# A mixture-of-experts kernel: when the pad rows of the dispatch table are written, and how the down weights are loaded

### What is the reference?

```python
x = x + attention(layernorm(x), ctx, ctx)          # x: (64, 64, 256), ctx: (64, 64, 64)
h = layernorm(x).reshape(4096, 256)
probs = softmax(h @ gate_w)                        # 32 experts
w, sel = top_k(probs, 8);  w = w / sum(w)
# every expert e takes the tokens that chose it (at most 2048):
y_e = (silu(h_e @ w_gate[e]) * (h_e @ w_up[e])) @ w_down[e]     # 256 -> 96 -> 256
out = x + scatter_add(w_e * y_e)                   # over the 8 experts of each token
```

### What was edited?

The pad writes no longer wait for the scatters. They wait for the first step of `tiles_known`, which is the write of the pads' places, and SyncE waits for the scatters behind its pad writes, before the row loads. The down weights are loaded one expert a frame behind that expert's gate and up weights, in 32 loads instead of 8. The amounts of data are the same.

```diff
-WG = 4
...
-        NGRP = NX // WG
-        WEIGHTS = 2 * NX + NGRP
+        WEIGHTS = 3 * NX
...
                     sp.dma_start(w_gu[:, :, bass.ds(e.n * (2 * I) + I * m, I)],
                                  w[bass.ds(e.n, 1), :, :].rearrange("o (c p) i -> p (o c) i", p=P)
                                  ).then_inc(weights_in, 16)
+                sp.dma_start(w_dn[:, bass.ds(e.n * E, E)],
+                             w_down[bass.ds(e.n, 1), :, :].rearrange("o i h -> i (o h)")).then_inc(weights_in, 16)
...
             sp.wait_ge(pool_ready, 3)
-            for g in range(NGRP):
-                wide = slice(WG * E * g, WG * E * (g + 1))
-                sp.dma_start(w_dn[:, wide].rearrange("i (e h) -> i e h", h=E),
-                             w_down[WG * g:WG * g + WG, :, :].rearrange("e i h -> i e h")).then_inc(weights_in, 16)
             sp.dma_start(table[NULL:NULL + P, :], pad_row[:, :]).then_inc(null_out, 16)
             run_frames(sp, frame, 2, 0, 1, 29, NT)
 
-            sp.wait_ge(tiles_known, 4)
-            for k in range(4):
-                sp.wait_ge(sent[k], 16 * K * (NT // 4))
+            sp.wait_ge(tiles_known, 1)
             with sp.Fori(0, NX // 16) as e:
                 ats = load_values(nc, mybir.EngineType.SP, pad_at[0:1, bass.ds(e * 8, 8)], NULL - P)
                 for at in ats:
                     sp.dma_start(table[bass.ds(at, P), :], pad_row[:, :]).then_inc(pads_out, 16)
+            sp.wait_ge(tiles_known, 5)
+            for k in range(4):
+                sp.wait_ge(sent[k], 16 * K * (NT // 4))
             sp.wait_ge(pads_out, 16 * NX)
             sp.wait_ge(null_out, 16)
             sp.wait_ge(routed, 2)
...
-            for k in range(4):
-                act.wait_ge(sent[k], 16 * K * (NT // 4))
-            act.wait_ge(tiles_known, 4)
+            act.wait_ge(tiles_known, 1)
             with act.Fori(NX // 16, NX // 8) as e:
                 ats = load_values(nc, mybir.EngineType.Activation, pad_at[0:1, bass.ds(e * 8, 8)], NULL - P)
                 for at in ats:
```

### What does the profiler show before the change?

The page is one execution under the profiler, slowest core; times in us unless marked ns, Lnnn a source line. Parts: engine busy times, 40 slices in busy tenths (PEclk is TensorE's granted clock), DMA queues, the critical chain, the costliest instruction groups (busy, mean ns, idle before and its releaser), DMA issues.

```text
span 1018.4 us, 25234 instructions
## 1 busy us (share of the span) xinstructions
PE 767.9 (75%) x6318; PEld 706.2 (69%) x6319; DVE 592.3 (58%) x2350; ACT 519.6 (51%) x1155; POOL 606.3 (60%) x618
## 2 busy tenths in 40 slices
PE   4998888788788887510799999999999999970000
PEld 4987877677778876410699999898989899960000
DVE  4677778887777778330344435444444444427996
ACT  5666666667776675100455555555555555540000
POOL 1016667677766677670266666666666666662553
PEclk9997689999987799555799999999999999985555
DMA  6636667766676686338566656666666665619996
GB/s 153 212 108 217 227 211 244 245 232 227 228 230 223 210 271 223 102 120 204 152 194 197 194 182 194 181 203 188 187 192 197 183 199 180 195 45 396 423 422 243
DMA packets 142202, 214.70 MB, mean 211 GB/s; under 512 B 48674, under 2 KB 105260, under 8 KB 138032
## 3 DMA queue, kind: packets, MB, share of 16 engines
q1 hardware_dynamic: 109488, 134.79, 42.7%
q0 software_dynamic: 26112, 72.53, 19.7%
q10 hardware_dynamic: 6528, 6.63, 2.2%
HBM read 98.61 MB, written 119.44 MB: 214 GB/s over the span
## 4 chain that ended last, share of the span: by engine, by line
PE 38%; DMA 7%; issue 4%; DVE 4%; POOL 3%; ACTq 1%; SPq 0%; ACT 0%; DVEq 0%; POOLq 0%
PE psum L1158 18%; PE psum L1168 11%; PE psum L1147 6%; DMA part<-parts 5%; PE psum L1176 3%; POOL table L518 2%; DVE part L1010 1%; DVE part L1006 1%; ACTq L673 1%; DMA table<-pad_row 1%; DVE total L1016 0%; DVE inner L987 0%; DMA rows<-table 0%; DMA table<-row,slot 0%; ACTq L136 0%
## 5 line engine op out<-in xcount | busy, mean ns | idle before, releaser
L556 POOL DMA_INDIRECT parts<-y,targets x288 | 284.1, 986 | 170.3 <-issue 107.3
L518 POOL DMA_INDIRECT table<-row,slot x256 | 252.2, 985 | 88.9 <-issue 85.6
L1158 PE MATMUL psum<-w_gu,x_t 128*128 x1152 | 212.2, 327 | 0.0
L987 DVE SCALAR_TENSOR_TENSOR inner<-gated,weight,psum 128x96 f32<-128x96 f32 x288 | 77.6, 311 | 189.2 <-ACT gated L687 189.1
L1158 PEld LDWEIGHTS psum<-w_gu,x_t 128*128 128x128 f32 x1152 | 184.4, 191 | 0.5 <-issue 0.2
L1168 PE MATMUL psum<-w_dn,h_t 96*128 x576 | 148.8, 380 | 1.9 <-ACT h_t L700 1.9
L695 ACT COPY y<-psum 128x512 f32<-128x512 f32 x144 | 84.5, 587 | 84.0 <-PE psum L1168 83.5
L1147 PE MATMUL psum<-con,rows 128*128 128x128 f32 x576 | 88.0, 276 | 50.0 <-DMA rows<-table 46.7
L681 ACT COPY x_t<-psum 128x512 f32<-128x512 f32 x144 | 85.2, 591 | 61.7 <-PE psum L1147 61.1
L1168 PEld LDWEIGHTS psum<-w_dn,h_t 96*128 96x128 f32 x576 | 105.4, 190 | 10.3 <-issue 2.4
L1147 PEld LDWEIGHTS psum<-con,rows 128*128 128x128 f32 x576 | 66.7, 141 | 53.5 <-issue 51.9
(11 more groups left out here) (107 smaller groups left out, 1090.7 us busy)
## 6 DMA issues: line engine op xcount, KB each, us to landing
rows<-table SPq DMA_DIRECT2D x288, 148.5 KB
parts<-zeros SPq DMA_DIRECT2D x32, 1024.0 KB, 5.7
part<-parts SPq DMA_DIRECT2D x32, 1024.0 KB, 13.7
parts<-y,targets POOLq DMA_INDIRECT x288, 2.5
x_q<-x SPq DMA_DIRECT2D x32, 128.0 KB
x_r<-x SPq DMA_DIRECT2D x32, 128.0 KB
table<-row,slot POOLq DMA_INDIRECT x256
out<-done ACTq DMA_DIRECT2D x8, 512.0 KB, 14.4
```

Source lines behind the costliest of these rows:

```text
L518: pool.indirect_dma_start(out=table[:, :], out_offset=bass.IndirectOffsetOnAxis(ap=slot[u.r][:, k:k + 1], axis=0), in_=row[u.r][:, :], in_ ...
L556: pool.indirect_dma_start(out=parts[:, :], out_offset=bass.IndirectOffsetOnAxis(ap=targets[s.r][:, i:i + 1], axis=0), in_=y[s.slot(4)][:, ...
L1158: last = pe.matmul(gu_p[s.slot(2)][:, 2 * I * i:2 * I * (i + 1)], x_t[s.slot(2)][:, i, c, :], w_gu[:, c, bass.ds(at * (2 * I), 2 * I)], st ...
```

### How fast was the old version?

| what | value |
|---|---|
| median of 3 runs | 1014.68 us (1010.93 to 1015.38) |
| profiled execution, its own time | 1020.26 us |
| its span in the profile | 1018.4 us |
| busy: TensorE, VectorE, ScalarE, GpSimd | 767.9, 592.3, 519.6, 606.3 us |
| mean granted TensorE clock | 0.86 |
| first stage | 0 to about 461 us |
| seam: no TensorE matmul | about 444 to 490 us |
| second stage | 490 to about 910 us |
| mean DMA share, 200 to 400 us | 0.71 |
| SyncE's issues in one frame (seven) | 254.39 to 259.42 us |

### What was predicted before the run?

The prediction took DMA work on pads and scatters to bound the seam, ending it at 471 instead of 486.75 us: 15.7 us, less 2 for disturbance. 1014.7 - 13.7 = 1001 us, range 996 to 1009.

### Did it help?

Faster: a run takes 1.5% less time than it did.

The changed kernel took 998.49 us (median of 4 runs, 995.5 to 1001.78) against 1013.49 us (4 runs, 1010.93 to 1015.38) of the kernel before; ratio 0.9854, 95% interval 0.9813 to 0.9896. The profiled execution took 1001.78 us, its span is 999.9 us.

A forecast was written before the change was run, and what follows sets the result against it.

The forecast's parts named there:

- The start of the pads: Seam between routing and expert stage: pads issued from about 442 to 457 us, while GpSimd issues its last 16 scatters.
- the landing of the last scatter: Floor of the seam: the last scatter lands at about 463 us.
- the work of the DMA engines: Second bound in the seam: pads and remaining scatters take 27 us of DMA work from 442, ending at 471 with landing.
- the allowance of 2: Seam: 2 us taken off the 15.7 us gain for two kinds of small packets disturbing each other, leaving 13.7.
- the sum: DMA work in the seam: 32 pads about 20 us, 16 scatters 6.6, about 2 for the last landing.
- The down weights: Loads spread over the frames, one more issue of about 0.5 us in each; nothing waited for them, counted 0.
- The case that the prediction named for the other side: Seam ends at 487 as before, and input loads are delayed 0.3 us in each of 32 frames: 1024 us.

### Why was the prediction right?

**The main cause.** The 32 pad writes of 4.9 MB no longer wait for the last scatters. From the moment at which the counts are known to the first row load it took 46.4 and 46.0 us in two traces of the kernel before, and 31.9 and 31.6 us in two of the changed kernel. The difference of 14.5 us is the gain: the medians differ by 15.0 us (1013.49 to 998.49). The rest of the span behind the first row load is 530.2 to 532.1 us in all seven traces. With the pad writes moved alone, that stretch was 31.7 us and the time 0.9894 of before (0.9855 to 0.9933); with the weights changed alone it was 45.6 us and the time 1.0035 (1.0002 to 1.0067). So moving the pads is the cause of the gain. Its size in time is less sharp than in the traces: with the pads moved alone the kernel took 12.0 us less than before, and a gain of 14.5 us (0.986) lies at the edge of that interval.

**The start of the pads.** The prediction had the pads issued from about 1 us behind the counts, over 15 us, beside GpSimd's last 16 scatters. They were issued 1.3 us behind the counts over 15.1 us. GpSimd's scatters kept their step of 1.27 us, and each of those beside the pads took 0.96 us on GpSimd, as before.

**The bound.** The prediction held two bounds against each other: the landing of the last scatter, 22 us behind the counts, and the work of the DMA engines. It took the second. That held: the chain of the changed kernel goes through the pads, the DMA share is 1.11 and 1.05 in the two stretches of 10 us, and with the pads held back by another 11.5 us the seam was 6.7 us longer and the time 0.9935 of before. By the Trainium skill, page "DMA: Bandwidth & Descriptors", section "Queues, rings and completion order", each DMA engine goes round the queues that have work for it, a packet at a time; the traces agree so far as pads and scatters went through together and their work added up; no run here shows the order of single packets.

**The size.** The prediction added 20 us of pads, 6.6 us of scatters and 2 us of landing, 29 in all from the first issue, and took another 2 us off for small packets that disturb each other: 13.7 us saved. Measured from the first issue to the last landing: 29.9 us. So 0.9 us of the allowance of 2 was used, and the seam gave 14.6 us from the counts to the free queue (45.7 to 31.1). The allowance is the term that was mis-sized. What disturbance there is cannot be told more closely: pads alone, for which the sum has 22 us with their landing, took 22.0 to 22.7 in three traces, and 16 scatters beside them added 6.9 to 7.9, 0.3 to 1.3 more than the sum's 6.6. With the pads held back until the last frame but one had landed, only 7 scatters ran beside them and added 2.4 to 3.0 us, where the sum gives 2.9: the price of a scatter was about the same in both. The time came 2.5 us below the 1001 forecast: 1.3 us of it because the gain was 15.0 and not 13.7, and 1.2 because the forecast started from 1014.7 for the kernel before, whose median beside the changed one was 1013.49.

**The down weights.** The prediction counted 0 for them, since no engine waited for these loads. The runs bear out that they give nothing by themselves: spread alone, they measured 0.35% slower, with an interval of 0.02% to 0.67%. It stays open whether the 0.35% are real. One more load in each frame could cost it, but the two kernels that have the pads moved point the other way (0.9894 with grouped loads, 0.9854 and 0.9856 with spread ones). Those intervals overlap, so that beside the moved pads a gain from spreading of some 0.4% is neither shown nor excluded. The case that the prediction named for the other side, a longer seam and 0.3 us more in each frame, did not come about: the seam was shorter, and the counts came at 436.1 to 438.3 us in four traces with spread loads and at 433.4 to 441.0 in three with grouped ones. The DMA share between 20 and 30 us did fall from 1.13 to 0.50 when the loads were spread, and until 29 us both traces show the same work at the same times: the crowd of transfers held up nobody.

**What the two first traces seemed to say.** Their spans differ by 18.5 us, 4.06 of them ahead of the counts, where the prediction had nothing. Read from these two traces, the spread weight loads look like the cause. They are not: with grouped loads and the pads moved the counts came at 436.22, with spread loads and the pads as before at 436.14, and the kernel before, run again, had them at 433.38 instead of 441.04; over twelve runs the spread loads alone gained no time. The 7.7 us between the two traces of the kernel before were all there by the first scatter (72.29 and 64.46 us), and the matmuls ahead of it differed in speed, as the last section shows. The first trace of the kernel before was of an execution above the median (1020.26 us against 1013.49).

### What carries over to other kernels?

When a fill-up of padding waits for the last data, ask what it really needs: in this kernel only the counts, known 22 us before the last scatter had landed. Price the overlap by adding the DMA work of both streams, not by the later of the two landings: here 23.6 us of waiting gave 14.5, and holding the pads back by 11.5 us cost only 6.7. And before a change is credited with a difference elsewhere in two traces, look at a second trace of the same kernel: the front stage moved by 7.7 us between two traces of one kernel, half of what the change gives.

### What did the runs show of the hardware?

The speed of the matmuls in the first 70 us differs between executions that do the same work at the same times. From TensorE's timeline of the first trace of the kernel before:

```profile
29.26 1.91 PE L1048 MATMUL psum<-con,s_sub 128*128 128x128 f32 x8
34.53 1.97 PE L1048 MATMUL psum<-con,s_sub 128*128 128x128 f32 x8
...
62.88 1.95 PE L1048 MATMUL psum<-con,s_sub 128*128 128x128 f32 x8
70.77 1.07 PE L1048 MATMUL psum<-con,s_sub 128*128 128x128 f32 x8
```

and of the changed kernel:

```profile
29.23 1.38 PE L1043 MATMUL psum<-con,s_sub 128*128 128x128 f32 x8
32.77 1.09 PE L1043 MATMUL psum<-con,s_sub 128*128 128x128 f32 x8
...
56.46 1.95 PE L1043 MATMUL psum<-con,s_sub 128*128 128x128 f32 x8
```

Eight transposes take 1.95 us at the lower level of the clock (1.2 GHz) and 1.07 at the upper (2.4 GHz). In the first the engine stayed at the lower level to beyond 62 us, although it was busy in 29.90 of the 30 us from 30 to 60; in the second it rose near 29 us, after the same instructions. Of the other five traces, two rose between 29 and 31 us, and three, the kernel before run again among them, had risen by 26 us: there a group of 32 matmuls of one shape took 1.11 us, for which the other four took 1.90 (shown are the kernel before, run again, and under it its first trace). These six were first slow again between about 31 and 44 us.

```profile
25.00 1.11 PE L1062 MATMUL psum<-v_t,probs 128*64 128x18 f32 x32
```

```profile
25.55 1.90 PE L1062 MATMUL psum<-v_t,probs 128*64 128x18 f32 x32
```

The column of the granted clock did not show this. It says 1.00 for 50 to 60 us in the first trace, at matmul durations which in the changed kernel stand beside 0.50. These are the stretches of the kernel before and, under them, of the changed one:

```profile
55.00:60.00 5.00, 5.00 (x26) 4.90 (x25) 2.32 (x9) 3.54 (x7) 0.00 (x0) 1.00 0.41 105
```

```profile
55.00:60.00 5.00, 5.00 (x46) 4.78 (x44) 3.97 (x20) 2.48 (x7) 0.23 (x1) 0.50 0.75 263
```

In all seven traces the column says 1.00 from 20 to 30 us, although eight transposes took 1.97 us at 21 us. So at the start of these traces the durations of one shape tell the level, and the column does not. By the Trainium skill, page "TensorE: Matmul & The Clock Gate", section "What's actually happening", the observation of activity does not start with the kernel, so that the moment of the rise differs from run to run, by half a microsecond either way as the page puts it. The traces agree that it differs, but here it lay before 26 us in three traces, between 29 and 31 in three, and beyond 62 in one: the measurement decides, and what held the clock down for so long in that one execution stays open.
